# Attention and experts on one core: in units 14 to 30 the next values and queries move behind the second score set, and all transposes into one run

### What is the reference?

```python
xn = layernorm(x)
kv = (xn @ w_kv_down) @ w_kv_up            # k, v = halves of it, 16 heads of 64
q = xn @ w_q
att = softmax(where(causal, q @ k.T * 64 ** -0.5, -inf))
attn = (att @ v) @ w_out
top1 = argmax(xn @ Wg.T)
xhat = layernorm(xn)
ffn = sum over e of (top1 == e) * (gelu((xhat * s_e + b_e) @ W1_e + b1_e) @ W2_e + b2_e)
return x + attn + ffn
```

### What was edited?

For steps 14 to 30 each engine gets an order of its own, and the tail (step 31) and steps 0 to 13 stay.

- TensorE, before: scores 0, 1; `pv`; scores 2; queries; banks 0, 1; values; keys; banks 2, 3, 4. After: scores 0, 1; values; queries; `pv`; scores 2; keys; banks 0, 1, 2, 4, 3.
- ScalarE, before: exponentials of sets 0, 1; high queries; exponentials of set 2; bank 1; values; high keys; bank 3. After: set 0 head 0; high queries; set 0 head 1; set 1 head 0; values; high keys; set 1 head 1; set 2; banks 4, 3.
- VectorE, before: minima 0, 1; sums 0; `keep`; minima 2; sums 1; low queries; bank 0; sums 2; `aside`; low keys; banks 2, 4. After: minima 0, 1; low queries; sums 0; `keep`; minima 2; sums 1; low keys; banks 0, 1, 2; sums 2; `aside`.
- PSUM: values go to `pt1`, and the banks 0 to 4 of transposes to `pt0`, `by`, `pt1`, `pt0`, `bx`.

```diff
+        def joined(u):
+            return LOGITS[-1] < u < UNITS - 1
+        def tb_of(u):
+            return (pt[0], by, pt[1], pt[0], bx) if joined(u) else (pt[0], pt[1], pt[0], pt[1], by)
+        def vbank(u):
+            return pt[1] if joined(u) else by
...
             def turned(u, k, m):                      # ScalarE
-                act.wait_ge(s_t, 5 * u + m + 1)
-                src = tb_of[m]
+                act.wait_ge(s_t, 5 * u + (8 - m if joined(u + 1) else m + 1))
+                src = tb_of(u + 1)[m]
...
             def step(u, k, scores=True, turns=True, more=True):                      # ScalarE
+                if joined(u):
+                    exps(u, k, 0, 0)
+                    high_queries_of(u + 1, 1 - k % 2)
+                    exps(u, k, 0, 1)
+                    exps(u, k, 1, 0)
+                    act.wait_ge(s_y, u - 1)
+                    values(u + 1, (k + 1) % ROUND)
+                    high_keys(u + 1, 1 - k % 2)
+                    exps(u, k, 1, 1)
+                    exps(u, k, 2, 0)
+                    exps(u, k, 2, 1)
+                    turned(u - 1, kp, 4)
+                    turned(u - 1, kp, 3)
+                    late(u)
+                    return
...
             def step(u, k, r, scores=True, turns=True, old=True, more=True):         # VectorE
+                if joined(u):
+                    minima(u, k, 0)
+                    minima(u, k, 1)
+                    low_queries_of(u + 1, 1 - i)
+                    inverse(u, i, 0)
+                    keep(u - 2, 2 * (r if k >= 2 else r - 1) + ko % 2, ko // 2)
+                    minima(u, k, 2)
+                    inverse(u, i, 1)
+                    low_keys(u + 1, 1 - i)
+                    turned(u - 1, kp, 0)
+                    turned(u - 1, kp, 1)
+                    turned(u - 1, kp, 2)
+                    inverse(u, i, 2)
+                    aside(u)
+                    return
...
             def step(u, k, r, scores=True, turns=True, old=True, more=True):         # TensorE
+                if joined(u):
+                    pe.wait_ge(v_k, u + 1)
+                    pe.wait_ge(a_e, 6 * u - 2)
+                    scores_of(u, k, 0)
+                    pe.wait_ge(a_e, 6 * u)
+                    scores_of(u, k, 1)
+                    pe.wait_ge(a_c, 2 * (u - 1))
+                    pe.wait_ge(v_c, 3 * (u - 1))
+                    if kn == 0:
+                        pe.wait_ge(d_wv, 16 * rn)
+                    project_v(kn, pt[1])
+                    if kn < 2 and rn > 0:
+                        pe.wait_ge(d_wqk[kn], 16 * rn)
+                    project_q(kn)
+                    pe.wait_ge(a_v, u)
+                    pv(ko)
+                    pe.wait_ge(a_e, 6 * u + 2)
+                    scores_of(u, k, 2)
+                    pe.wait_ge(v_q, u + 2)
+                    project_k(kn)
+                    pe.wait_ge(g_n, 3 * (u - 1) + 1)
+                    turn(u - 1, kp, 0)
+                    pe.wait_ge(v_n, u - 1)
+                    turn(u - 1, kp, 1)
+                    pe.wait_ge(g_n, 3 * (u - 1) + 2)
+                    pe.wait_ge(a_v, u + 2)
+                    turn(u - 1, kp, 2)
+                    pe.wait_ge(g_n, 3 * (u - 1) + 3)
+                    pe.wait_ge(v_k, u + 2)
+                    turn(u - 1, kp, 4)
+                    pe.wait_ge(v_c, 3 * (u - 1) + 1)
+                    turn(u - 1, kp, 3)
+                    return
```

More of the change, by code:

```diff
@@ L181, in attention_and_experts @@
         TURN_SET = (0, 0, 1, 1, 2)
-        tb_of = (pt[0], pt[1], pt[0], pt[1], by)
+        def joined(u):
[4 more added lines that the diff above has]
+            return pt[1] if joined(u) else by
         ROOTS = ((0, slice(0, TT)), (0, slice(TT, NT)), (1, slice(0, NT)))
@@ L396, in values @@
                 j = TT // 2 * (k % 2)
-                nc.scalar.activation(VS[k // 2 % 2][:, j:j + TT // 2, :], by[:].rearrange("p (t c) -> p t c", c=2 * P),
+                nc.scalar.activation(VS[k // 2 % 2][:, j:j + TT // 2, :],
+                                     vbank(n - 1)[:].rearrange("p (t c) -> p t c", c=2 * P),
                                      ACT.Copy).then_inc(a_v, 1)
@@ L609, in low_keys, with minima @@
                 nc.vector.tensor_tensor(KL[i][:], bx[:], KH[i][:].bitcast(F32), ALU.subtract).then_inc(v_k, 1)
-            def minima(u, k, n):
+            def minima(u, k, n, heads=range(2)):
                 i = k % 2
                 dve.wait_ge(s_st, 3 * u + n + 1)
-                for h in range(2):
+                for h in heads:
                     src = sbank[(3 * k + n) % 2][h]
@@ L838, in project_k, with project_v @@
                 last.then_inc(s_k, 1)
-            def project_v(k):
+            def project_v(k, dst):
                 for t in range(TT // 2):
@@ L845, in project_v @@
                     for n, (xx, w) in enumerate(((xh, 0), (xh, 1), (xl, 0))):
-                        last = mm(by[:, 2 * P * t:2 * P * (t + 1)].rearrange("p (q c) -> p q c", q=2), xx[:, c],
+                        last = mm(dst[:, 2 * P * t:2 * P * (t + 1)].rearrange("p (q c) -> p q c", q=2), xx[:, c],
                                   w_v[:, :, w, :], start=n == 0, stop=n == 2)
@@ L862, in turn @@
             def turn(u, k, m):
-                i, dst = k % 2, tb_of[m]
+                i, dst = k % 2, tb_of(u + 1)[m]
                 for h, j, c0 in TURNS[m]:
@@ L919, in step @@
                         pe.wait_ge(v_xl, 3)
-                    project_v(kn)
+                    project_v(kn, by)
                     pe.wait_ge(v_q, u + 2)
@@ L968, in _ @@
             pe.wait_ge(v_fold, 2)
-            project_v(0)
+            project_v(0, by)
             pe.wait_ge(v_q, 1)
```

### Where does the old version spend its time?

How to read it: one execution, slowest core, us unless ns; L and a number is a source line. 1 busy time by engine, 2 the same in 40 slices (tenths; PEclk the granted TensorE clock), 3 DMA queues, 4 the chain that set the end, 5 groups by cost and what they waited for, 6 DMA issues and landing times.

```text
span 385.5 us, 7578 instructions
## 1 busy us (share of the span) xinstructions
PE 362.5 (94%) x2580; PEld 269.3 (70%) x2580; DVE 314.8 (82%) x1054; ACT 265.6 (69%) x790; POOL 300.9 (78%) x300
## 2 busy tenths in 40 slices
PE   3668999999999999999999999999999999999996
PEld 2456777777777777777777777777777777645674
DVE  4757888878888888898899999999889889675984
ACT  2357777757777777777777777777777788636881
POOL 2399998877888888899998899999999899501441
PEclk9889999999999999999999999999999999999999
DMA  8100000001000000010000000300000000300001
GB/s 241 68 2 2 0 2 1 2 29 55 3 2 0 2 1 3 29 54 2 2 3 2 0 3 27 111 1 3 2 0 2 1 3 10 101 2 0 27 27 55
DMA packets 11497, 8.42 MB, mean 22 GB/s; under 512 B 1570, under 2 KB 10308, under 8 KB 11460
## 3 DMA queue, kind: packets, MB, share of 16 engines
q1 hardware_dynamic: 10884, 7.49, 6.2%
q10 hardware_dynamic: 576, 0.46, 0.4%
HBM read 4.54 MB, written 1.05 MB: 14 GB/s over the span
## 4 chain that ended last, share of the span: by engine, by line
PE 60%; ACT 24%; DVE 12%; issue 1%; DMA 1%; ACTq 0%; DVEq 0%
PE s L858 19%; PE by L875 19%; ACT PR L406 8%; PE bx L831 7%; DVE KL L609 6%; ACT QH L387 5%; ACT KH L391 4%; ACT VS L397 4%; ACT PT L415 3%; PE pt L1030 2%; PE pt L1036 2%; PE pt L1031 2%; PE s L991 1%; DMA yT<-in_L_attn_w_kv_up_dram 1%; DVE PT L637 1%
## 5 line engine op out<-in xcount | busy, mean ns | idle before, releaser
L314 POOL TENSOR_SCALAR PR<-PR,rden 128x512 f32<-128x512 f32 (+3 forms) x256 | 273.5, 1089 | 32.2 <-DVE rden L631 32.2
L406 ACT ACTIVATE PR<-s,mn 128x512 f32<-128x512 f32 (+3 forms) x256 | 132.0, 527 | 59.9 <-DVE mn L619 59.9
L619 DVE CUSTOM_DVE_ANT_0 s<-s,pos_qk 128x512 f32<-128x512 f32 (+3 forms) x256 | 117.4, 518 | 2.8 <-PE s L858 2.6
L875 PE MATMUL by<-PT,VS 128*64 128x256 f32 (+3 forms) x512 | 76.0, 439 | 0.3 <-issue 0.3
L866 PE MATMUL pt<-ident,PR 128*128 128x128 f32 x512 | 66.5, 273 | 0.3 <-DVE PT L637 0.3
L866 PEld LDWEIGHTS pt<-ident,PR 128*128 128x128 f32 x512 | 59.5, 140 | 9.6 <-issue 0.8
L875 PEld LDWEIGHTS by<-PT,VS 128*64 128x64 f32 x512 | 34.1, 136 | 37.4 <-issue 31.2
L858 PE MATMUL s<-KH,QH 64*128 64x512 f32 (+3 forms) x256 | 47.2, 365 | 9.3 <-DVE KL L609 6.7
L406 ACT ACTIVATION_READ_ACCUMULATOR PR<-s,mn 128x1 f32 x256 | 52.4, 205 | 0.0
L415 ACT ACTIVATE PT<-pt 128x512 f32<-128x512 f32 (+2 forms) x96 | 40.4, 456 | 9.7 <-PE pt L866 9.7
L637 DVE COPY PT<-pt 128x512 f32<-128x512 f32 (+2 forms) x96 | 45.5, 502 | 1.3 <-PE pt L866 1.3
(11 more groups left out here) (182 smaller groups left out, 548.7 us busy)
## 6 DMA issues: line engine op xcount, KB each, us to landing
w_qk<-w_later SPq DMA_DIRECT2D x6, 256.0 KB, 2.3
yT<-in_L_attn_x_dram SPq DMA_DIRECT2D x4, 256.0 KB, 4.9
PR<-in_L_attn_x_dram SPq DMA_DIRECT2D x4, 256.0 KB, 3.8
yT<-in_L_attn_w_kv_up_dram SPq DMA_DIRECT2D x2, 384.0 KB, 5.3
w_v<-w_later SPq DMA_DIRECT2D x3, 256.0 KB, 2.5
out_dram<-VS SPq DMA_DIRECT2D x3, 256.0 KB, 2.2
w_later<-in_L_attn_w_out_dram SPq DMA_DIRECT2D x1, 512.0 KB
yT<-in_L_attn_w_q_dram SPq DMA_DIRECT2D x1, 384.0 KB, 5.9
```

The source lines that it names most:

```text
L314: last = nc.gpsimd.tensor_scalar(rows, rows, rden[i][:, col:col + 1], None, ALU.mult)
L406: last = nc.scalar.activation(PR[i][h][:, ROWS[j]:ROWS[j] + w], src[:, c0:c0 + w], ACT.Exp, scale=-1.0, bias=mn[i][:, col:col + 1], accum_ ...
L619: last = nc.vector.tensor_tensor_reduce(out=src[:, c0:c0 + w], in0=src[:, c0:c0 + w], in1=pos_qk[:, 512 - w:512], scale=1.0, scalar=3.0e38 ...
L875: last = mm(by[h * DH:(h + 1) * DH, j * P:T], VS[s][:, j, i * P + h * DH:i * P + (h + 1) * DH], PT[h][:, j, j * P:T], start=j == 0, stop=j ...
```

### How fast was the old version?

| what | value |
|---|---|
| median of 3 runs | 387.56 us (387.43 to 388.04) |
| profiled execution: its time, its span | 387.45 us, 385.5 us |
| PE, DVE, ACT, POOL busy | 362.5, 314.8, 265.6, 300.9 us (94%, 82%, 69%, 78%) |
| window 158.9 to 307.8 us (16 steps): PE, DVE, ACT, POOL busy | 146.3, 134.8, 111.7, 134.5 of 148.9 us |
| first score matmul of step 14, of step 30, and of step 31 | 158.55 us, 308.68 us, and behind the low keys that end at 317.96 us |
| chain that ended last | PE 60%, ACT 24%, DVE 12% |
| copy of a transposed 128x512 bank by DVE, and of the high keys by ACT | 0.68 us, 0.60 us |
| granted TensorE clock in that window | 1.00 |

### Faster or slower?

New time over old: 1.0608, so slower.

The changed kernel takes 411.06 us (median of 4 runs, 410.51 to 411.59) against 387.56 us: ratio 1.0608, 95% interval 1.0592 to 1.0623. It is slower by 23.5 us.

What follows compares the result with a forecast made beforehand. TensorE was taken to set the pace. Its waits for the low keys and bank 0's copy would lengthen a step from 9.37 to about 10.55 us, some 20 us in 17 steps, giving 407.5 us, between 401.5 and 411.5.

Steps and rivals of the forecast that it cites:

- the mechanism: In steps 14 to 30, bank 4 waits for the late low keys and TensorE idles 1.3 us; slower, chance 0.94.
- Times inside the step: From the first score matmul: keys end on TensorE after 6.95 us, low keys run from about 8.8 to 9.5 us.
- The term that was too small: End of the step: bank 3's four transposes end at about 10.5 us, making a step about 10.55 us.
- Bank 3 and the copy of bank 0: After bank 4, bank 3 waits until 10.1 us for VectorE's copy of bank 0, which stands behind the low keys.
- The other side: High keys and set 1 fall earlier, bank 4 never waits; saves 0.2 us a step, about 384.5 us; faster 0.04.

### Why was the prediction right, and where it was short?

The change moved the next values and queries ahead of `pv`, and all five banks of transposes into one run behind the keys, in 17 steps. The forecast was slower, 407.5 us, between 401.5 and 411.5, because TensorE would stand still in each step until VectorE's late low keys freed the keys' bank for bank 4's transposes. 411.06 us was measured: the mechanism is as said, but the time lies only 0.44 us inside the range, as one term was too small and about 1 us came from outside the 17 steps, which the forecast did not consider.

- **The main cause.** ScalarE's new order puts the exponentials of set 1, head 1 (0.92 us) right behind the high keys, and VectorE's new order puts the sums that need them (0.18 us) ahead of the low keys. Bank 4 is written over the keys and must wait for the low keys. TensorE therefore stands 1.34 us in a step, where it had waited 0.27 us for the low keys before, and a step grew by 1.33 us on the mean, 22.7 us in 17 steps. (The wait and the growth are nearly equal by chance: the growth is the added wait of 1.07 us and about 0.26 us of smaller losses, among them a longer gap ahead of the next scores and a short wait of bank 3, both told below.) With only these exponentials put back ahead of the values, the kernel took 393.59 us: 17.5 of the 23.5 us came back with TensorE's list untouched, 16.6 of them in these steps, and the wait fell to 0.37 us. With only the low keys and the copy of bank 0 moved ahead of the sums it took 394.95 us, and its steps were as short, 9.74 us. Two different cuts of the same link give the same step. By the Trainium skill, the queues of ScalarE and VectorE are strictly first in, first out ("PSUM — Partial Sum Buffer", Engine vs sequencer instructions). The trace agrees: VectorE is idle for 1.50 us ahead of the sums, and for the last 0.94 us of them the low keys behind the sums have their input.
- **Times inside the step.** Said: from the first score to the end of the keys 6.95 us, low keys from 8.8 to 9.5 us, TensorE idle 1.3 us ahead of bank 4. Measured from the first score matmul (245.23): next work at 6.99 us (252.22), low keys from 8.82 to 9.48 us (254.05 to 254.71), idle 1.34 us. This part held.
- **The term that was too small.** Said: bank 3 starts at 10.1 and its four transposes end at 10.5 us, a step of 10.55 us and 20 us in all. Bank 3 did start at 10.13 us, but the next scores came 0.59 us behind it (255.36 to 255.95) where 0.45 was allowed; four transposes followed by more of their kind take 0.43 us. The 17 steps grew by 22.7 us in place of 20, which is 2.7 of the 3.6 us that were missing. The other 1 us lay ahead of step 14, where the change does nothing: step 14 starts at 159.52 us, in the kernel before at 158.55 and in the four experiments at 158.29 to 158.95 us. What makes it stays open.
- **Bank 3 and the copy of bank 0.** Said: bank 3 waits for VectorE's copy of bank 0, which stands behind the low keys. It does, but at a small price: the copy ends 0.06 us before bank 3 starts (255.30, 255.36), when bank 4's own four transposes, 0.43 us from 254.86, are through at 255.29. It grows to a real wait only when the sums are put between low keys and copy: with low keys alone moved, the kernel took 400.1 us and bank 3 started 0.88 us behind bank 4.
- **The other side.** It was held possible that gathered transposes win 0.2 us a step if bank 4 never waits. Nothing of that showed. With the exponentials put back and half the low keys left out, TensorE's waits in the run are down to about 0.1 us ahead of bank 4 and 0.07 us ahead of bank 3, and a step is still 9.47 us against 9.31 in most steps of the kernel before and 9.38 on their mean. The 20 transposes from their first start to the next scores take 2.50 us there (250.49 to 252.99). In the kernel before, eight take 0.79 us (229.81 to 230.60) and the other twelve 1.58 us (232.18 to 233.76), its wait for the low keys included: 2.37 us.

```profile
229.81 1.04 PE L866 MATMUL pt<-ident,PR 128*128 128x128 f32 x8
...
233.06 0.60 PE L866 MATMUL by<-ident,PR 128*128 128x128 f32 x4
233.76 0.50 PE L858 MATMUL s<-KH,QH 64*128 64x512 f32 x2
```

So gathering made no transpose cheaper, and it put two waits, for the low keys and for a copy, at the end of the run, where TensorE has nothing else to do.
- **Why the kernel before has it better.** There, 1.3 us of transposes (banks 2, 3, 4) stand between the keys and the scores that wait for the low keys, and nothing is left to do behind the low keys: the next scores start 0.06 us after they end (233.70, 233.76). After the change the same 12 transposes follow the keys, but eight more (about 1.1 us with the gap to the scores) come behind the low keys. The keys are ready only 0.7 us earlier in the step (6.99 against 7.73 us), so even with the exponentials put back a step is 0.36 us longer on the mean (9.74 against 9.38), which makes the 6 us that are left. Cutting 0.27 us from the low keys gave back 0.27 us of it, 4.4 us in all; the last 1.6 us were not taken apart.
- **Clock.** It plays no part in the steps: the mean granted clock is 0.991 in the run with the exponentials put back and 0.995 in the changed kernel, and 1.00 in the steps in question.

### What carries over to other kernels?

When a buffer is given a second user, its release joins the chain, so follow what stands ahead of that release in every engine's list, not only the data: here the exponentials of one head and one reciprocal, which TensorE did not need at that moment, cost 16.6 us in 17 steps. Put the instruction that frees a shared bank ahead of anything in its list that waits for another engine. And before gathering work, see what it was covering: transposes that run while the low keys are being made fill a wait, and those that must come behind the low keys add to the step.

### What did the runs show of the hardware?

- A longer run made no transpose cheaper: in the changed kernel four took 0.43 us, in the kernel before eight took 0.88 us (232.18 to 233.06). One lasts 0.27 us by the page of the profile (mean 273 ns before, 275 ns after), and in a run they overlap, one starting every 0.11 us. The Trainium skill ("TensorE: Matmul & The Clock Gate", Part 4: PE-mode transpose) gives about 275 ns for a bf16 one in a kernel. These traces show the same duration for float32, and it is the pace, 0.11 us, that a run of them costs. Where the run ends in scores, whose matmuls use 64 rows, 0.59 us pass from the last four's start to the first of them, 0.16 us over the pace. It was 0.58 to 0.59 us in the changed kernel and all four experiments (252.40 to 252.99 with half of the low keys); what makes it was not tried.
- TensorE did not start anew at once behind a wait: bank 4 began 0.14 to 0.16 us after the low keys' end, in the changed kernel and all four experiments, but the scores of the kernel before began 0.06 us after it, and bank 3 0.06 us after the copy. The cause of the difference stays open.
- An order that leaves the steps equally long can still cost time behind them: with the sums behind the copy of bank 0, the steps were 9.74 us, as with the exponentials moved instead, but the kernel took 394.95 against 393.59 us, and the chain behind them then showed 16.17 us of GpSimd.
